# A gated-expert kernel: an earlier first table, an earlier batch 3, and statistics spread over tile slots

## The edit

The statistics of batches 5 to 7 (`rest_sums`, `rest_mean_var`) move from before table 0 into slots 3 to 7, and their inverse root moves from ScalarE and VectorE to GpSimd (`rest_power`, slot 7). The statistics of batch 4 are cut up and put into earlier places of VectorE's list. Table 0 now stands ahead of batch 2's residual. Batch 3's scan and its product with W_out move from slots 0 and 1 to before tile 0, with a larger number of products of ones beside them. The table load of Silu comes after `relu(3)`. The offset and tags of batch 2, table 2's start and the normalising of batch 2's rows come one slot, or a part of one, later; table 1 comes before the first fetch of w1 and before `put(2)`.

```diff
--- before.py
+++ after.py
@@ -49,6 +49,7 @@
 ROWS = 3
 
 REST = 5
+REST_SUMS = ((0, 3), (3, 6), (6, 9), (9, 12))
 X_LOADS = 5
 PAIRS = 4
 
@@ -560,9 +561,21 @@
                     send_row(b, n)
             late_power(3, 0, 2, (a["mean_square"], 3), mean_square[0][:], sd3[0], rs3[0])
 
+            def rest_power():
+                pool.wait_ge(rest["mv"], 1)
+                pool.tensor_tensor(rest_sd[:], rest_mv[:, :, 1],
+                                   eps[:].broadcast_to([P, (B - REST) * G]),
+                                   ALU.add).then_inc(rest["sd"], 1)
+                pool.wait_ge(rest["sd"], 1)
+                pool.tensor_tensor(rest_rs[:], rest_sd[:],
+                                   minus_half[:].broadcast_to([P, (B - REST) * G]),
+                                   ALU.pow).then_inc(rest["rs"], 1)
+
             for k, s, t in slots():
                 a_slot(k, s, t)
                 send_y(t - 4)
+                if t == 3 + len(REST_SUMS):
+                    rest_power()
                 if t == FIRST_OLD_TILES + 9:
                     one_over_sd(0, *SD_GROUPS[0])
                 elif t == FIRST_OLD_TILES + 11:
@@ -622,11 +635,6 @@
                 act.wait_ge(a["mv1"], b + 1)
                 act.activation(mean1[b][:], mv1[b][:, :, 0], ACT.Copy,
                                scale=-D ** -0.5).then_inc(a["mean1"], 1)
-
-            def rest_root():
-                act.wait_ge(rest["mv"], 1)
-                act.activation(rest_sd[:], rest_mv[:, :, 1], ACT.Sqrt,
-                               bias=eps[:]).then_inc(rest["sd"], 1)
 
             def rest_means():
                 act.wait_ge(rest["mv"], 1)
@@ -837,11 +845,10 @@
             mean_of_x(4)
             squares2(2)
             root2(2)
-            rest_root()
-            act.activation(unused[:], eps[:], ACT.Silu)
             keep_z(6)
             keep_z(7)
             relu(3)
+            act.activation(unused[:], eps[:], ACT.Silu)
             chunk_of(0)
             fetch_w0(0)
             squares(2, 0, G)
@@ -856,8 +863,8 @@
                 chunk_of(t + 1)
                 gate_curve(t - 1)
                 fetch_w0(t + 1)
-                if t < 2:
-                    normalise3(2, G // 2 * t, G // 2 * (t + 1))
+                if t in (1, 2):
+                    normalise3(2, G // 2 * (t - 1), G // 2 * t)
                 a_slot(t, 1)
                 a_slot(t, 2)
                 if t == FIRST_OLD_TILES + 11:
@@ -942,11 +949,13 @@
                 else:
                     dve.wait_ge(a[f"late_rs{k}"], b - root_last + 1)
 
-            def sums1(b):
-                dve.wait_ge(s_x[min(b, X_LOADS - 1)], 16)
-                for j in range(G):
+            def sums1(b, first=0, end=G):
+                if first == 0:
+                    dve.wait_ge(s_x[min(b, X_LOADS - 1)], 16)
+                for j in range(first, end):
                     last = dve.bn_stats(stats1[b][:, j, :], x_tile(b, j))
-                last.then_inc(a["stats1"], 1)
+                if end == G:
+                    last.then_inc(a["stats1"], 1)
 
             def scale_half(b, h):
 
@@ -979,15 +988,13 @@
                 if end == (B - REST) * G:
                     last.then_inc(rest["stats"], 1)
 
-            def rest_mean_var():
-                dve.wait_ge(rest["stats"], 1)
-                for n in range((B - REST) * G):
+            def rest_mean_var(first, end):
+                if first == 0:
+                    dve.wait_ge(rest["stats"], 1)
+                for n in range(first, end):
                     last = dve.bn_aggr(rest_mv[:, n, :], rest_stats[:, n, :])
-                last.then_inc(rest["mv"], 1)
-
-            def rest_inverse():
-                dve.wait_ge(rest["sd"], 1)
-                dve.reciprocal(rest_rs[:], rest_sd[:]).then_inc(rest["rs"], 1)
+                if end == (B - REST) * G:
+                    last.then_inc(rest["mv"], 1)
 
             def mix_rows(b):
                 dve.wait_ge(a["shifted"], b - TURNED_FROM + 1)
@@ -1357,7 +1364,7 @@
                         tags(to_put)
                         put(to_put)
                 else:
-                    if to_scan is not None:
+                    if to_scan is not None and to_scan > FIRST_IN_SLOTS:
                         scan(to_scan)
                     if to_top is not None:
                         choice(to_top)
@@ -1517,57 +1524,65 @@
             choice(0)
             choose(0)
             offset3(0)
+            sums1(4, 0, 1)
             put(0)
             tags(0)
             scan(1)
             start1(2)
             start1(3)
             scale_z(2)
+            sums1(4, 1, 2)
             residual(1)
             top(1)
             choice(1)
             choose(1)
+            sums1(4, 2, G)
             offset3(1)
             put(1)
             tags(1)
             scan(2)
             scale_z(3)
-            start1(4)
-            rest_sums(0, (B - REST) * G)
-            rest_mean_var()
-            inverse(1, 4, REST, sd1, rs1)
+            mean_var(1, 4, mv1, stats1)
             table_start(0)
             table_end(0)
+            residual(2)
             use_tiles(0)
-            residual(2)
             top(2)
             choice(2)
+            scan(3)
             choose(2)
-            rest_inverse()
+            inverse(1, 4, REST, sd1, rs1)
+            table_start(1)
+            table_end(1)
             chunk_of(0)
+            chunk_of(1)
             fetch_w1(0)
             put(2)
-            table_start(1)
-            table_end(1)
-            use_tiles(1)
+            fetch_w1(1)
 
             for k, s, t in slots():
-                if t == 0:
-                    offset3(2)
-                    tags(2)
-                elif t == 1:
-                    table_start(2)
-                elif t == 3:
+                if t == 3:
                     table_end(2)
                 elif t == 4:
                     use_tiles(2)
                 if k in ROUNDS:
                     table_slot(k + 2, s, 0)
                     a_slot(t, 0)
-                chunk_of(t + 1)
-                times_gate_curve(t - 1)
-                fetch_w1(t + 1)
+                if t > 0:
+                    chunk_of(t + 1)
+                    times_gate_curve(t - 1)
+                    fetch_w1(t + 1)
                 pairs_of_tiles(t)
+                if t == 1:
+                    offset3(2)
+                    tags(2)
+                    use_tiles(1)
+                elif t == 2:
+                    table_start(2)
+                elif 3 <= t < 3 + len(REST_SUMS):
+                    rest_sums(*REST_SUMS[t - 3])
+                elif t == 3 + len(REST_SUMS):
+                    rest_mean_var(0, (B - REST) * G)
                 if k in ROUNDS:
                     table_slot(k + 2, s, 1)
                     a_slot(t, 1)
@@ -1744,7 +1759,7 @@
             def a_slot(t, part):
                 to_turn, to_w_out, to_rank = (batch_at(t, ahead) for ahead in (19, 15, 10))
                 if part == 0:
-                    if to_w_out is not None:
+                    if to_w_out is not None and to_w_out > FIRST_IN_SLOTS:
                         times_w_out(to_w_out)
                 else:
                     if to_turn is not None:
@@ -1836,10 +1851,12 @@
             times_folded(6)
             times_folded(7)
             mix_and_turn(3)
-            pe.wait_ge(a["z_kept"], B - 3)
-            fill(p_l1, 7)
+            pe.wait_ge(a["count"], 2)
+            fill(p_choice, 8)
+            times_w_out(3)
             ranks(2)
             pe.wait_ge(a["z_kept"], B - 2)
+            fill(p_l1, 2)
 
             for k, s, t in slots():
 
@@ -1847,7 +1864,7 @@
                     pe.wait_ge(c["xeT"], t)
                 turn_tile(t)
                 if t == 0:
-                    fill(p_l1, 2)
+                    fill(p_l1, 1)
                 two_layers(t - 1)
                 a_slot(t, 0)
                 chunk_of(t)
```

## What the kernel has to compute

```python
x = x + layernorm(rnn(layernorm(x)))
#   rnn: inp = mix * x + (1 - mix) * shifted;  h = relu(inp @ W_in.T + b_in)
#        state = state * decay + h  (scan over the 512 tokens);  out = states @ W_out.T + b_out
x = x + layernorm(experts(layernorm(x)))
#   experts: logits = x @ gate (8 columns), top 2, softmax of the two
#        y = (silu(x @ w0[e]) * (x @ w1[e])) @ wo[e], summed with the two weights
```

## Baseline

| what | value |
|---|---|
| time, median of 3 runs | 271.58 us (270.92 to 273.17) |
| profiled execution, its own time | 271.02 us |
| its span in the profile | 269.2 us |
| TensorE (PE) busy | 242.1 us, 90% |
| VectorE (DVE) / ScalarE (ACT) / GpSimd (POOL) busy | 184.7 / 180.0 / 167.3 us |
| chain that ended last, share of PE | 79% |
| product of the gate on VectorE, L1369, mean | 689 ns |

### Profiler output for the unedited kernel

How to read it: one execution, slowest core, us unless ns; L and a number is a source line. 1 busy time by engine, 2 the same in 40 slices (tenths; PEclk the granted TensorE clock), 3 DMA queues, 4 the chain that set the end, 5 groups by cost and what they waited for, 6 DMA issues and landing times.

```text
span 269.2 us, 8125 instructions
## 1 busy us (share of the span) xinstructions
PE 242.1 (90%) x2071; PEld 230.2 (86%) x2071; DVE 184.7 (69%) x811; ACT 180.0 (67%) x521; POOL 167.3 (62%) x190
## 2 busy tenths in 40 slices
PE   6977847899999999999999999999999999999800
PEld 2745726899999999999999999999999999999700
DVE  4678997877756876776678677843434334998754
ACT  3176775677778768696776678656566565668592
POOL 3317773786787878877788877775324233277740
PEclk9999995999999999999999999999999999999965
DMA  6999972313421321331132123323232209302048
GB/s 172 289 322 369 358 222 54 81 41 84 121 70 43 99 73 39 84 92 51 45 89 82 42 71 92 110 87 95 75 92 56 62 19 358 159 18 97 13 152 234
DMA packets 29676, 31.70 MB, mean 118 GB/s; under 512 B 4779, under 2 KB 22189, under 8 KB 29505
## 3 DMA queue, kind: packets, MB, share of 16 engines
q1 hardware_dynamic: 24448, 22.56, 27.8%
q0 software_dynamic: 4320, 8.50, 9.1%
q10 hardware_dynamic: 864, 0.13, 0.3%
HBM read 19.58 MB, written 12.05 MB: 117 GB/s over the span
## 4 chain that ended last, share of the span: by engine, by line
PE 79%; DVE 11%; DMA 3%; issue 2%; ACT 2%; DVEq 1%; SPq 0%; POOL 0%; POOLq 0%
PE bank L1763 47%; PE bank L1800 24%; PE bank L1758 3%; PE bank L1714 2%; DVE sb_early L1002 2%; DMA sb_gate_w<-in_L_ffn_gate_kernel 1%; DMA sb_early<-pair_rows 1%; PE bank L1664 1%; DVE sb_x L1017 1%; DVE sb_stats L948 1%; DVE sb_rest_stats L978 1%; PE bank L1682 1%; DMA pair_rows<-sb_y_rows,sb_y_pair 1%; PE bank L1690 1%; ACT sb_square L647 1%
## 5 line engine op out<-in xcount | busy, mean ns | idle before, releaser
L1763 PE MATMUL bank<-sb_xeT,sb_w_now 128*128 128x128 f32 x1136 | 140.5, 277 | 0.0
L1763 PEld LDWEIGHTS bank<-sb_xeT,sb_w_now 128*128 128x128 f32 x1136 | 134.4, 194 | 0.5 <-issue 0.3
L527 POOL DMA_INDIRECT pair_rows<-sb_y_rows,sb_y_pair x71 | 74.6, 1050 | 51.3 <-ACT sb_y_rows L771 30.3
L1369 DVE TENSOR_TENSOR sb_gated<-bank,sb_silu 128x512 f32<-128x512 f32 x71 | 48.9, 689 | 59.1 <-PE bank L1763 51.6
L514 POOL DMA_INDIRECT expert_rows<-sb_row,sb_place x64 | 64.4, 1006 | 30.1 <-issue 16.4
L1800 PE MATMUL bank<-sb_w_raw,sb_gated 128*128 x568 | 75.4, 276 | 0.1
L1800 PEld LDWEIGHTS bank<-sb_w_raw,sb_gated 128*128 128x128 f32 x568 | 69.1, 192 | 0.3 <-issue 0.2
L742 ACT ACTIVATE sb_silu<-bank 128x512 f32<-128x512 f32 x71 | 42.3, 595 | 17.4 <-PE bank L1763 17.4
L737 ACT ACTIVATE sb_xeT<-bank 128x128 f32<-128x128 f32 x71 | 19.5, 274 | 44.4 <-PE bank L1758 43.5
L760 ACT ACTIVATE sb_w_now<-sb_w_raw 128x512 f32 x71 | 44.3, 624 | 0.4 <-issue 0.4
L1388 DVE COPY sb_w_now<-sb_w_raw 128x512 f32 x71 | 30.1, 424 | 1.4 <-issue 1.4
(11 more groups left out here) (204 smaller groups left out, 252.5 us busy)
## 6 DMA issues: line engine op xcount, KB each, us to landing
sb_taken_rows<-expert_rows SPq DMA_DIRECT2D x71, 65.5 KB, 1.9
sb_w_raw<-in_L_ffn_w SPq DMA_DIRECT2D x2, 2048.0 KB, 16.4
sb_pairs_early<-pair_rows SPq DMA_DIRECT2D x3, 1024.0 KB, 6.9
out_dram<-sb_x SPq DMA_DIRECT2D x3, 512.0 KB, 3.2
pair_rows<-sb_y_rows,sb_y_pair POOLq DMA_INDIRECT x71, 2.3
sb_x<-in_L_attn_x SPq DMA_DIRECT2D x4, 256.0 KB, 4.1
sb_pairs_early<-in_x_turned SPq DMA_DIRECT2D x4, 256.0 KB, 4.5
sb_pairs_early<-in_x_turned SPq DMA_DIRECT2D x1, 1024.0 KB, 8.0
```

What stands on the lines that cost most here:

```text
L527: pool.indirect_dma_start(pair_rows[:, :], bass.IndirectOffsetOnAxis(ap=y_pair[group % 2][:, t % PAIRS:t % PAIRS + 1], axis=0), y_rows[slo ...
L1369: dve.tensor_tensor(gated[t % 2][:], p_l2[:], silu[t % 2][:], ALU.mult).then_inc(c["gated"], 1)
L1763: last = pe.matmul(to[:, n * P:(n + 1) * P], w[:, n * P:(n + 1) * P], x, start=True, stop=True)
```

## A guess before measuring

TensorE is never idle from about 49 us to the end of the tiles, so the start of that stretch, paced before it by VectorE's list, sets the time. Sum: 271.6 - 0.8 = 270.8 us, range 268.8 to 272.3.

## Timing with the edit

New time over old: 1.0103, so slower.

The changed kernel takes 274.39 us (median of 4 runs, 274.36 to 274.72) against 271.28 us for the kernel before (4 runs, 270.92 to 273.17): ratio 1.0103, 95% interval 1.0055 to 1.0151. It is slower, by some 3 us. The profiled execution took 274.36 us, with a span of 272.6 us (269.2 before). The prediction was 270.8 us.

A forecast was written before the change was run, and what follows sets the result against it.

The forecast's parts named there:

- An earlier start of the tiles, 4 to 5 us: Ahead of the tiles: statistics of 2.39 + 0.90 us leave VectorE's list, so tile 1 starts some 4 to 5 us earlier.
- The gain is stopped in slot 4 by the root that comes from GpSimd: Slot 4: VectorE's residual of batch 3 waits for GpSimd's inverse root, so TensorE can gain only about 1.1 us.
- The forecast gain: Slot 4: TensorE gains about 1.1 us, with batch 2's first row scatter at about 46.3 us, 0.9 us earlier.
- The root of 12 columns, estimated at 2.7 us: On GpSimd: the new root takes 2.7 us with the addition before it, estimated from 1.75 us for 8 columns.
- The idle time of GpSimd in slots 7 and 8 pays for most of it, and batch 3's rows go out at their old time: GpSimd, slots 7 and 8: idle 1.25 and 0.94 us pay for 1.6 us; batch 3's rows are reached at their old time.
- my balance: GpSimd, slots 7 and 8: root of 2.7 us against 1.6 us paid by idle time, 0.9 us from an earlier scatter.
- The statistics in the tile slots: VectorE: 2.39 + 0.90 us of statistics leave the list ahead of the tiles; no cost was named for their new place.
- Later roots hold the residuals, with under a microsecond of slack: Later batches: GpSimd's next roots hold the residuals at nearly the old times, with under a microsecond of slack.
- the strongest way to a slower kernel: Root nearer 4 us or first scatter not earlier: later residuals a microsecond or two late, 272.5 us; slower by over 1% 0.05.

## Afterwards

### Why the prediction was wrong

**The main cause.** The change puts a new handover from VectorE to GpSimd into slot 7 (a slot is the part of each engine's list that belongs to one tile): the inverse root of batches 5 to 7 waits for aggregates that now come late in VectorE's own slot, and blocks everything behind it on GpSimd. GpSimd stood idle for 2.52 us there and then worked 2.6 us (0.20 + 2.32, with the gaps); batch 3's row scatters started at 72.05 us, not 67.81, batch 4's residual at 83.86, not 80.64, and the gate product of tile 11, which TensorE needs, 3.23 us late. With products of ones added so that TensorE's granted clock was 1.00 in the profiled execution of both, the kernel took 273.68 us with this root and 271.59 us with it left out. With the statistics done four groups to a slot, so that the aggregates were ready one slot earlier, and the root unchanged, it took 272.06 us, against 274.39 us for the changed kernel.

**An earlier start of the tiles, 4 to 5 us: right.** TensorE began the two first layers of tile 1 at 44.92 us instead of 48.94, and the gate product of tile 0 started at 45.09 us instead of 49.17.

**The gain is stopped in slot 4 by the root that comes from GpSimd: right in mechanism, mis-sized.** VectorE waited 1.80 us before batch 3's residual, where it had waited 0.46, and TensorE had a hole of 1.98 us. I had the first row scatter of batch 2 at 46.3 us, 0.9 earlier than before; it went out at 47.91, 0.66 us later. So instead of 1.1 us, 0.1 us was left at tile 3, and that only because the six scatters and the root took 8.7 us from the first start to the end, where they had taken 9.5. The reason for the late scatter is ahead of it: from 24 to 26 us the granted clock was 0.50, that is 1.2 GHz in place of 2.4. The folded products of batch 3 took 1.90 us, where they took 1.19, and the squares of batch 1 started at 27.96 us instead of 26.16. With four products of ones in the hole before them, the clock stayed at 1.0 in the profiled execution, the first scatter went out at 46.95 us, and 1.07 us were left at tile 3. The forecast gain thus came with the scatter only 0.3 us earlier and not 0.9; the quicker scatters and root, which I had not foreseen, gave the rest, and that is luck. With products of ones in all the early holes and the clock at 1.0 in the profiled execution, the kernel took 273.68 us, 0.8% above the kernel before (interval 0.5 to 1.1%), against 1.0% (0.6 to 1.5%) for the changed kernel: the clock is the smaller part of the loss, and how much it is worth these intervals do not resolve. Nor was the clock held in the kernel before, where it was 0.50 from 40 to 46 us.

**The root of 12 columns, estimated at 2.7 us: right.** It took 2.6 us with the addition and the gaps, and 2.8 us in the kernel before with nothing but that root moved to GpSimd.

**The idle time of GpSimd in slots 7 and 8 pays for most of it, and batch 3's rows go out at their old time: this step failed.** I priced the root as work only, and asked where its time fits, not when its input is there. What the runs showed in its place is a wait of 2.52 us and batch 3's rows 4.24 us late. I took from the diff that the aggregates move to slot 7, the same slot as the root, and never laid VectorE's end of slot 7 beside GpSimd's. In the kernel before VectorE's gate product of tile 6 ran from 66.50 to 67.19 us, and the aggregates stand behind it and a fetch of 0.42 us: with their 0.90 us they could not end before about 68.4 us, while GpSimd was free at 66.87. That estimate was to be had from the trace before. They ended at 69.17 us, since VectorE had also become later (its gate product from 0.11 us ahead at tile 4 to 0.83 behind at tile 6).

The idle time was counted too high as well. Of the 1.25 and 0.94 us, the first stands before the result scatter of slot 7, and the root stands behind that scatter, so only the second could pay. With nothing but the root moved in the kernel before, and the statistics left in place, there was no wait, but the 1.25 us stayed idle and batch 3's rows went out at 69.70 us instead of 67.81: 1.9 us late, where my balance gives 1.1 without an earlier scatter. The time was 271.57 us against 271.35 all the same, as the root of batch 4 came only 0.7 us late; one result scatter on the way took 1.00 us there and 1.96 in the kernel before. So the forecast that the work of the root costs little held, but not by the balance I had drawn.

**The statistics in the tile slots: a term put at nothing.** I took their 2.39 + 0.90 us off VectorE's list ahead of tile 0 and counted nothing where they come back. With the root left out and the clock at 1.00, the gate product went from 0.62 us ahead of the kernel before at tile 3 to 0.42 behind at tile 7, and from tile 5's gate product to tile 6's VectorE took 3.90 us, 0.67 of it statistics, against 3.33 before. This is read from the timelines; no run leaves the statistics at their old place in the changed kernel, so their price is not isolated.

**Later roots hold the residuals, with under a microsecond of slack: right for batch 4.** GpSimd was 3.5 us late at its root (82.50 us instead of 79.04), and so the gate product of tile 11 was 3.23 us late. Nothing gave it back: the difference was 3.28 us at tile 69. The roots of batches 5 to 7 held VectorE 0.94, 0.94 and 0.67 us, as before; TensorE waited 0.2 us in all from 90 to 250 us and had no idle time in which to catch up. I had named this as the strongest way to a slower kernel, with 272.5 us, but by a dearer root or a later scatter and not by a wait.

### What to carry to other kernels

When work moves from one engine to another, price two things: how long it takes there, and when its input is ready against when the receiving engine gets to it. An engine that serves its list in order stands still for the second. Put such a handover at least one slot behind its input; here one slot was worth 2.3 us, while the work of the root with no wait before it changed the time by 0.2 us, within the noise. Ask too where in the receiving list the work stands: idle time ahead of that place does not pay for it. And an early start buys nothing while the nearly saturated engine that feeds the residuals does not start earlier too.

### What the runs showed of the hardware

TensorE's granted clock fell to 0.50 behind short holes, and not in the same place in each kernel: at 24 us in the changed kernel, after holes of 0.54 and 0.99 us, while the kernel before had holes of 0.52 and 0.99 us there and kept 1.00; at 60 us with the root left out, after a hole of 1.96 us, while the changed kernel kept 1.00 after one of 1.98; and from 40 to 46 us in the kernel before, after a hole of 3.39 us. A fall cost 1.1 to 1.6 us where it was: 1.1 from tile 4 to tile 5 with the root left out (a step of 1.44 us, 0.36 in the changed kernel), 1.5 on the two first layers of tile 0 in the kernel before (3.40 us, which take 1.95), and 1.6 in the changed kernel (squares of batch 1 1.80 us late, behind products that began 0.23 late). The Trainium skill, TensorE: Matmul & The Clock Gate, section What's actually happening, says that the clock has a half and a full rate, set by how busy the array has been; the rows agree on the two levels, 0.50 and 1.00.

An inverse root by a power on GpSimd took 2.32 us for 12 columns, about 1.0 to 1.3 for 4; before, the root on ScalarE took 0.30 us and the reciprocal on VectorE 0.22. The Trainium skill, GPSIMD Engine Reference, section Engine selection, names VectorE for elementwise work and has GpSimd about twice as slow for operations of two inputs. The gap here is wider, 2.32 us against 0.52, but between different operations: a power on one side, a root and a reciprocal on the other.

A row scatter on GpSimd came every 1.26 us (0.96 busy and 0.30 before it). With eight row scatters, eight result scatters and two roots for every eight tiles, that engine, at 62% of the span busy by the page, had no free time from 69 to 161 us in the kernel before. The busy share did not show it.
